# Turned one-hots of layer 1 split between VectorE and ScalarE, and a second tile a turn fetched by columns

**Profiler page.** The page is one execution under the profiler, slowest core; times in us unless marked ns, Lnnn a source line. Parts: engine busy times, 40 slices in busy tenths (PEclk is TensorE's granted clock), DMA queues, the critical chain, the costliest instruction groups (busy, mean ns, idle before and its releaser), DMA issues.

```text
span 3739.0 us, 72987 instructions
## 1 busy us (share of the span) xinstructions
PE 2288.2 (61%) x11195; PEld 1914.9 (51%) x11196; DVE 1840.3 (49%) x16430; ACT 1916.1 (51%) x11738; POOL 2768.2 (74%) x2940
## 2 busy tenths in 40 slices
PE   3565556566556555565565666665766766665666
PEld 2443444444444444344365656665666656665565
DVE  5454545454455545455444444444544444454454
ACT  4454545464555546455454545544644555464554
POOL 7777777777777777777477777777777777777775
PEclk8665666566666666666556656556655666666666
DMA  4222222222222222222122222322322222222322
GB/s 118 66 62 60 63 65 63 61 64 66 63 62 63 65 63 62 63 66 63 43 77 70 77 72 73 82 69 73 82 73 77 77 73 77 73 82 64 82 77 56
DMA packets 237463, 260.61 MB, mean 70 GB/s; under 512 B 134348, under 2 KB 145580, under 8 KB 236944
## 3 DMA queue, kind: packets, MB, share of 16 engines
q1 hardware_dynamic: 129400, 135.75, 12.4%
q0 software_dynamic: 93824, 96.26, 11.8%
q10 hardware_dynamic: 13784, 24.83, 2.1%
HBM read 243.66 MB, written 12.93 MB: 69 GB/s over the span
## 4 chain that ended last, share of the span: by engine, by line
POOL 65%; issue 24%; DVE 4%; PE 3%; DVEq 2%; ACT 1%; POOLq 1%; DMA 0%; ACTq 0%; SPq 0%
POOL gat L415 65%; DVE turned L302 2%; PE sum_ps L591 1%; DVEq L295 1%; PE z_ps L670 1%; DVEq L300 1%; PE z_ps L603 1%; POOLq L312 0%; PE wide_ps L644 0%; DVEq L334 0%; DVE x_b L823 0%; DVE gat L832 0%; PE z_ps L613 0%; DVE hot L773 0%; PE z_ps L623 0%
## 5 line engine op out<-in xcount | busy, mean ns | idle before, releaser
L415 POOL DMA_INDIRECT gat<-A_dram,idx x1480 | 1396.5, 944 | 491.8 <-issue 491.8
L415 POOL DMA_INDIRECT gat<-in_x,idx x1452 | 1370.8, 944 | 448.7 <-issue 442.3
L591 PE MATMUL sum_ps<-hot,msg 128*64 128x96 f32 (+1 forms) x6272 | 1014.3, 348 | 580.3 <-ACT msg L483 574.4
L302 DVE COPY turned<-nodes 64x1 f32 x14336 | 969.4, 149 | 716.4 <-issue 712.1
L591 PEld LDWEIGHTS sum_ps<-hot,msg 128*64 128x64 f32 (+1 forms) x6272 | 921.9, 214 | 677.5 <-ACT msg L483 667.4
L498 ACT ACTIVATE turned<-nodes 64x1 f32 x10752 | 1058.5, 186 | 342.1 <-issue 339.8
L670 PE MATMUL z_ps<-B_win,attr 97*128 97x64 f32 x3136 | 646.2, 394 | 435.5 <-ACT attr L540 435.4
L670 PEld LDWEIGHTS z_ps<-B_win,attr 97*128 97x128 f32 x3136 | 615.7, 302 | 472.9 <-ACT attr L540 259.3
L483 ACT ACTIVATE msg<-gat 128x512 f32<-128x512 f32 x392 | 246.2, 628 | 708.1 <-DVE gat L835 518.2
L773 DVE TENSOR_TENSOR hot<-dst_rel,wide_ps 128x768 f32<-128x768 f32 x392 | 367.5, 943 | 301.3 <-issue 301.3
L832 DVE TENSOR_TENSOR gat<-z_ps,gat 128x512 f32<-128x512 f32 x392 | 256.2, 653 | 488.9 <-PE z_ps L623 161.7
(11 more groups left out here) (83 smaller groups left out, 775.0 us busy)
## 6 DMA issues: line engine op xcount, KB each, us to landing
attr<-in_dst_row SPq DMA_DIRECT2D x196, 384.0 KB
attr<-in_ea SPq DMA_DIRECT2D x196, 256.0 KB
gat<-A_dram,idx POOLq DMA_INDIRECT x1480
gat<-in_x,idx POOLq DMA_INDIRECT x1452
idx<-in_src SPq DMA_DIRECT2D x395, 4.0 KB
B_win<-B_dram SPq DMA_DIRECT2D x196, 24.0 KB
x_b<-in_x ACTq DMA_DIRECT2D x15, 224.0 KB, 2.8
x_b<-x_dram ACTq DMA_DIRECT2D x15, 224.0 KB, 2.9
```

The lines of the kernel that those rows point to most:

```text
L302: ins = copy(turned[:, SLOTS[u], e:e + 1], col)
L415: pool.indirect_dma_start(out=gat[:, u, j * D:(j + 1) * D], out_offset=None, in_=table[:, :], in_offset=bass.IndirectOffsetOnAxis(ap=idx[: ...
L591: mm = pe.matmul(sum_ps[u % 2][0:rows, 0:WIN], msg[:, u, j, 0:rows], hot[:, u, j, :], start=(j == 0), stop=(j == TILES - 1))
```

**Starting point.**

| what | before |
|---|---|
| time, median of 3 runs (lowest to highest) | 3741.77 us (3739.46 to 3742.13) |
| the profiled execution: its time, its span | 3740.85 us, 3739.0 us |
| busy, share of the span: GpSimd | 2768.2 us, 74% |
| TensorE matmul; weight load | 2288.2 us, 61%; 1914.9 us, 51% |
| ScalarE; VectorE | 1916.1 us, 51%; 1840.3 us, 49% |
| gathers from `x` (layer 0); from `A_dram` (layer 1) | 1452; 1480 |
| L537 and L540, the two operations of `hotT`, 96x1024 | 196 each; 1134 and 1148 ns |
| L773, VectorE's `hot`, 128x768 | 392; 943 ns |
| L498, ScalarE's column copies, in a turn of layer 1 | runs of 16 in 1.59 us, about 0.36 us idle before most |
| L302, VectorE's column copies, in a turn of layer 1 | runs of 16 in 1.05 us, about 1.03 us idle before most |

**Computes.**

```python
def layer0(x, src, dst, edge_attr, W, b, eps):
    msg = relu(x[src] + edge_attr)
    agg = segment_sum(msg, dst, num_segments=N)
    return relu(((1 + eps) * x + agg) @ W.T + b)

def layer1(h, e, src, dst, W1, b1, W2, b2):          # e: one number per edge
    x = concatenate([h[src], h[dst], e], axis=1)
    m = relu(x @ W1 + b1) @ W2 + b2
    return segment_sum(m, dst, num_segments=N)

x = layernorm(x + layer0(x, src, dst, edge_attr, W, b, eps))
x = layernorm(x + layer1(x, edge_weight, src, dst, W1, b1, W2, b2))
```

**Modification.** In layer 1 the eighth tile of group 4 is now fetched by columns as well, on ScalarE; that of group 6 is copied in later steps (2 to 5 where it was 0 to 3). For groups 1, 3 and 5 VectorE makes the turned one-hots, by one operation that adds the node offset and compares with zero, between `make_hot` of that group and the add of the group before it; ScalarE makes those of groups 0, 2, 4 and 6 as before. Layer 0 is unchanged.

```diff
 ACT_PICKED = ({4: (0, 0, 0, 1, 1, 1, 2, 2), 6: (2, 3, 3, 3, 4, 4, 4, 5)},
-              {6: (0, 0, 1, 1, 2, 2, 3, 3)})
+              {4: (0, 0, 0, 1, 1, 1, 2, 2), 6: (2, 3, 3, 3, 4, 4, 4, 5)})
+
+VEC_HOTT = (1, 3, 5)
...
-        far_made = ring_sem("far_made")
+        far_made = {u: sem(f"far_made{u}") for u in range(RING) if u not in VEC_HOTT}
...
             def turn1(k, t, m, own):          # ScalarE
                 make_hotT(t, own, 0)
                 for u in range(RING):
-                    if u + 1 < RING:
+                    if u + 1 < RING and u + 1 not in VEC_HOTT:
                         make_hotT(t, own, u + 1)
                     relu(m, u)
                     pick_columns(act, copy_column, ACT_PICKED, 1, t, u)
...
+            def make_hotT(t, own, u):         # VectorE
+
+                dve.wait_ge(dst_spread[u], own * 16)
+                dve.tensor_scalar(hotT[0:WIN, u % 2], dst_cols(u), node_behind[:, bass.ds(t * RING + u, 1)], 0.0,
+                                  ALU.add, ALU.is_equal).then_inc(hotT_made[u], 1)
+
             def turn1(k, t, m, own):          # VectorE
                 cols = windows_of(1, t)
                 make_hot(t, m, 0)
                 for u in range(RING):
                     if u + 1 < RING:
                         make_hot(t, m, u + 1)
+                        if u + 1 in VEC_HOTT:
+                            make_hotT(t, own, u + 1)
                     dve.wait_ge(gathered[u], m * (16 * TILES))
                     dve.wait_ge(B_spread[u], own + 1)
                     add_up(1, u, m)
```

**Outcome.** The edit cost 4.7% of the run time.

The kernel after the change takes 3912.99 us (median; 3911.85 to 3925.16) where the kernel before takes 3741.69: a ratio of 1.0466 with a 95% interval of 1.0445 to 1.0488, 171 us slower. That lies within the forecast range, 43 us above the forecast time of 3870.

The account below looks back on a forecast made before the run. The loop behind GpSimd, delayed by what the change puts into it, was to decide: 28 x 5 = 140 us, less 14 x 0.8 = 11, about 130 us longer, so 3870 us, range 3730 to 3950.

Parts of the forecast that it names:

- The gain of 35 us for 28 gathers fewer: GpSimd, layer 1: one gather fewer in each of 28 turns at 1.25 us, leaving 3707 us if GpSimd alone set the end.
- The spare of the loop behind GpSimd: Loop behind GpSimd's gathers: only about 0.8 us to spare in two turns, where GpSimd would save 2.5 us.
- Group 6's turned one-hots behind 48 copies: ScalarE, step 4: group 6's one-hots wait behind 48 copies; add of group 4 to 6 takes 16.7 us, 3.9 more a turn.
- Up to 2 us for 16 more copies ahead of group 2's one-hots: ScalarE: sixteen more column copies stand ahead of group 2's one-hots and cost up to 2 us a turn.
- 1 to 2 us for VectorE's three operations: VectorE: its three new operations, about 1 us each by its 128x768 compare, cost another 1 to 2 us a turn.
- I count 5 of these 7 to 8 us: Loop, per turn: of the added delays' sum of 7 to 8 us, 5 counted, 28 x 5 = 140 us.
- The other side: ScalarE's saved 6.8 us pays for its copies, buffers absorb the lag, GpSimd sets the end at 3707 us; faster 0.19.

**Why the prediction came near, and what it missed.**

The change made the kernel 171 us slower (3741.7 to 3913.0 us). Two causes make up nearly all of it, about half each. The first is order: the change moved ScalarE's copies for group 6's tile to later steps to make room for a second tile, and 48 of them came to stand ahead of group 6's turned one-hots, on which TensorE's spread, the next sums, the lift and VectorE's add wait in turn. With only these one-hots put ahead of the copies, and the same work, the kernel took 3839 us on a chip where the whole change, by its ratio, is 3921: 82 us back. The second is the second tile's copies on ScalarE: with all but one of them left out it took 3843 us, 1.0252 of the kernel before where the whole change is 1.0466, about 80 us back; the step between turns was then 1.5 us shorter and that from group 2 to 3 2.1, while the next grew by 1.0. With both edits it took 3760 us, 0.4% above the kernel before on that chip. Why the second tile's copies make ScalarE start its turns later is in part open.

- **The gain of 35 us for 28 gathers fewer, if GpSimd sets the end.** A gather's price was right, but the 35 us were not to be had. After the change VectorE waited for a gather once in layer 1 (22 times before), and GpSimd stood still 139 of 1400 us for index lists. Those waits follow from the slow loop: loading the lists a group sooner left the time at 1.0464 of before, against 1.0466, and with both delays taken out 9 of the 139 us were left.
- **The spare of the loop behind GpSimd, 0.8 us in two turns.** The forecast took it from one pair of turns, and no run measured it. The trace of the kernel before bears out that it is small, though not the figure: from 2200 to 3600 us eleven adds waited for a gather, and TensorE's last product for that group had ended 0.4 to 1.0 us before the add in eight of them, 2.3 to 4.6 us in three. That is 16 us in 21 turns, an estimate of 0.8 us a turn, beside the 6.2 us by which the turn grew (66.7 to 72.9); 27 x 6.2 = 167 us.
- **Group 6's turned one-hots behind 48 copies: 16.7 us from the add of group 4 to that of group 6 instead of 12.85, 3.9 us more a turn.** The mechanism was right: 16.6 us in one turn after the change, 16.8 in the mean, and 13.6 in a turn with the one-hots put first. The size was too large: against the mean turn of before, which includes waits for gathers (14.8 us), it is 2.1, and the run with the one-hots first gave back 82 / 28 = 2.9 us a turn.
- **Up to 2 us for 16 more copies ahead of group 2's one-hots.** From the add of group 1 to that of group 3 the loop took 1.5 us more (15.5 to 17.0), and 15.0 with the second tile's copies left out.
- **1 to 2 us for VectorE's three operations, at about 1 us each.** This term was not borne out. One took 0.75 us in the mean; with ScalarE making all the one-hots instead, the kernel took 1.047 of before, no less than the whole change, though that exchange may hide two costs that offset each other. Where VectorE's operations did cost, in the kernel that has them alone (1.0057), GpSimd's gathers were longer, 965 ns instead of 944, which the forecast did not have.
- **"I count 5 of these 7 to 8 us"**, the sum of the terms above, a turn. No row gave this discount, and the sum came out 40 us short. The steps within the turn grew by 4.3 us; the other 1.9 us lie between two turns, where the forecast had nothing. That a sum with one term too large, one not borne out and one missing came within 43 us is in part luck. ScalarE's idle time ahead of the first one-hot of a turn was 2.9 us before and 5.5 after, 5.4 to 5.5 in all kernels with the second tile's copies, and 2.8 to 3.0 in those without. Around a batch VectorE's first add waits for that one-hot, so the step there grew from 26.4 to 29.3 us; with the second tile's copies left out it was 26.3. Between turns without a batch it grew from 13.1 to 14.1 us and stayed at 14.0 with these copies out; the cause of that 1 us was not sought.
- **The other side, that 6.8 us of one-hots saved on ScalarE pay for its copies**, fell: the exchange was worth nothing in sum, since with ScalarE making all seven one-hots the kernel was no slower. What the runs show to count on ScalarE is what stands ahead of the operation that others wait for.

ScalarE's restart after a batch, kernel before (start us, us, instruction, idle before):

```profile
2610.11 0.36 ACTq L494 DMA_DIRECT2D x_b<-x_dram  x1
2611.38 1.28 ACT L537 ACT_TABLE_LOAD   x1 [4.13 <-issue]
2612.67 1.15 ACT L537 ACTIVATE attr<-attr,node_behind 96x1024 f32<-96x1024 int32 x1
```

and after:

```profile
2782.11 1.58 ACT L500 ACTIVATE turned<-nodes 64x1 f32 x16
...
2806.24 0.36 ACTq L496 DMA_DIRECT2D x_b<-x_dram  x1
2810.35 1.28 ACT L539 ACT_TABLE_LOAD   x1 [7.00 <-issue]
2811.64 1.15 ACT L539 ACTIVATE attr<-attr,node_behind 96x1024 f32<-96x1024 int32 x1
```

From the end of its last issue to the table load ScalarE stood 0.9 us before and 3.8 us after, waiting for nothing that the profile shows. The chain that ended last, kernel after, runs through this restart to VectorE's first add:

```profile
2806.95 3.13 issue
2810.35 1.28 ACT L539
2811.64 1.16 ACT attr L539
2812.82 1.16 ACT attr L542
2814.46 3.68 PE z_ps L672 x16
2818.17 0.70 DVE gat L834
```

The last copy (first of the lines after the change) had ended 23 us before the pause began, so no copy still running held ScalarE there. That leaves the longer program as the likely cause, but it is not shown: every kernel without the second tile's copies also has the shorter program.

**What to carry to other kernels.**

Before work is taken off the busiest engine, ask how long the loop behind it would take by itself: here TensorE's products were done only 0.4 to 1.0 us before most of the gathers that VectorE's adds waited for. So the 1.25 us a turn that GpSimd was to save could hardly be had in full, while nearly all of a longer delay in the loop showed in the time. On an engine that works through its program in order, ask of each operation that others wait for what stands ahead of it: moving two operations ahead of 48 copies gave back 82 us at no cost, while giving 6.8 us a turn of one-hots to VectorE gave nothing. When a table of steps is moved as a whole, go through what each step then stands ahead of.

**What the runs showed of the hardware.**

A VectorE operation can lengthen GpSimd's gathers. With the three 96x1024 `tensor_scalar` operations a turn, gathers of layer 1 took 956 to 965 ns in the mean, without them 944 and 945. In the kernel with VectorE's one-hots alone, 98 of the 1480 gathers overlapped such an operation and took 0.94 to 1.58 us; none of the others took more than 0.96 us. The operation itself took 0.75 us in the mean, where the 128x768 `tensor_tensor` compare takes 0.94. The Trainium skill, "SBUF — State Buffer", section "Who interferes with whom", says that a VectorE instruction in a two-port mode, which `tensor_scalar` can enter and `tensor_tensor` cannot, holds the port pair it shares with GpSimd, and that descriptor generation on GpSimd then waits. By that rule the gathers under `tensor_scalar` should stretch, and the trace agrees for these operations: 1.57 us for a gather that began with one. Under the normalisation's 128x64 `tensor_scalar` operations, about 0.33 us each, no gather of the kernel before took more than 1.01 us.

ScalarE's idle time at the head of a turn was longer in the kernels with the longer program: 2.8 to 3.0 us where the instruction queue moved 3.69 MB, 5.4 to 5.5 us where it moved 4.81 MB. The Trainium skill, "Runtime: NRT & Kernel Launch", section "Instruction fetch mechanics", says that a taken branch to a place outside the engine's small instruction window must wait for a fetch. The rows fit that and do not prove it, as the longer program and the second tile's copies always came together.
